# Thirteen more products of ones in TensorE's first waits, in an attention, RWKV and feed-forward kernel

**Trace summary.** How to read it: one execution, slowest core, us unless ns; L and a number is a source line. 1 busy time by engine, 2 the same in 40 slices (tenths; PEclk the granted TensorE clock), 3 DMA queues, 4 the chain that set the end, 5 groups by cost and what they waited for, 6 DMA issues and landing times.

```text
span 250.9 us, 5223 instructions; the slowest of 8 cores (247.7 to 250.9 us)
## 1 busy us (share of the span) xinstructions
PE 226.0 (90%) x1678; PEld 157.7 (63%) x1678; DVE 192.9 (77%) x607; ACT 160.8 (64%) x338; POOL 100.5 (40%) x130
## 2 busy tenths in 40 slices
PE   1787987898999999999989999999999999988687
PEld 0443544555666676757668658666777676777567
DVE  5337894899999999999998995387987888463580
ACT  2047985977946874747585556864695748934564
POOL 3178989476524331221578921300301105331140
PEclk9999997999999999999999999999999999999999
DMA  6561255967691885587630000000000000000001
GB/s 172 173 143 18 58 80 83 132 103 108 72 129 37 103 124 90 108 156 152 84 59 4 0 0 5 1 3 0 3 3 1 3 1 4 0 4 0 0 0 44
DMA packets 8122, 14.18 MB, mean 57 GB/s; under 512 B 1146, under 2 KB 2170, under 8 KB 8090
## 3 DMA queue, kind: packets, MB, share of 16 engines
q1 hardware_dynamic: 7248, 12.26, 29.4%
q10 hardware_dynamic: 576, 1.03, 1.5%
q0 software_dynamic: 272, 0.56, 1.4%
HBM read 4.02 MB, written 0.26 MB: 17 GB/s over the span
## 4 chain that ended last, share of the span: by engine, by line
PE 37%; DVE 19%; issue 4%; SPq 2%; DMA 2%; ACT 1%; POOL 1%; DVEq 0%; POOLq 0%
PE shared L612 9%; PE shared L639 8%; PE shared L590 6%; DVE mx L1033 6%; DVE shared L1030 5%; PE shared L678 3%; PE shared L696 2%; SPq L1344 1%; PE shared L495 1%; PE shared L708 1%; DMA k<-cont 1%; PE shared L648 1%; DVE mx L1030 1%; PE shared L709 1%; PE shared L487 1%
## 5 line engine op out<-in xcount | busy, mean ns | idle before, releaser
L850 ACT ACTIVATE probs<-shared 128x512 f32<-128x512 f32 (+1 forms) x160 | 79.1, 569 | 34.6 <-PE shared L612 18.7
L590 PE MATMUL shared<-k,q 121*128 121x512 f32 (+2 forms) x192 | 62.6, 403 | 5.0 <-issue 3.0
L1030 DVE CUSTOM_DVE_ANT_0 shared<-shared,future_strip 128x128 f32<-128x128 f32 (+3 forms) x128 | 61.3, 500 | 5.5 <-PE shared L590 5.0
L612 PE MATMUL shared<-q,k 123*128 123x256 f32 x320 | 56.2, 299 | 0.6 <-DMA q<-m_parts 0.5
L612 PEld LDWEIGHTS shared<-q,k 123*128 123x128 f32 x320 | 45.6, 189 | 9.2 <-issue 3.4
L1033 DVE TENSOR_REDUCE mx<-shared 128x1 f32<-128x512 f32 x64 | 43.9, 686 | 6.7 <-PE shared L590 6.4
L590 PEld LDWEIGHTS shared<-k,q 121*128 121x128 f32 x192 | 32.7, 191 | 20.5 <-issue 7.9
L1260 POOL TENSOR_SCALAR_AFFINE_SELECT probs<-probs 128x256 f32<-128x256 f32 x48 | 19.9, 427 | 62.7 <-ACT probs L850 62.2
L639 PE MATMUL shared<-probs,v_all 128*32 128x256 f32 (+1 forms) x640 | 38.4, 363 | 0.2
L639 PEld LDWEIGHTS shared<-probs,v_all 128*32 128x32 f32 x640 | 17.1, 109 | 15.7 <-issue 4.5
L1198 POOL TENSOR_TENSOR rstd<-var_eps,half_neg 128x1 f32<-128x1 f32 (+2 forms) x13 | 9.6, 742 | 38.5 <-DVE var_eps L958 38.5
(11 more groups left out here) (149 smaller groups left out, 340.7 us busy)
## 6 DMA issues: line engine op xcount, KB each, us to landing
q<-rope SPq DMA_DIRECT2D x12, 256.0 KB
q<-cont SPq DMA_DIRECT2D x24, 64.0 KB
k<-cont SPq DMA_DIRECT2D x24, 64.0 KB
k<-rope SPq DMA_DIRECT2D x6, 256.0 KB, 6.5
k<-probs SPq DMA_DIRECT2D x6, 256.0 KB, 5.6
table<-rope_table SPq DMA_DIRECT2D x2, 512.0 KB, 6.9
w_early<-early ACTq DMA_DIRECT2D x1, 640.0 KB, 9.0
xs<-x SPq DMA_DIRECT2D x2, 256.0 KB, 4.2
```

The costliest lines, as they stand in the source:

```text
L590: give(nc.tensor.matmul(ps[:, 0:wide], q_stack[i // HB][0:FLAG_ROW + 1, HG * g + h, i % HB * P:(i % HB + 1) * P], k_stack[kh][0:FLAG_ROW + ...
L612: ins = nc.tensor.matmul(ps[:, hh * Q:(hh + 1) * Q], k_stack[j // HB][0:NROW, h, j % HB * P:(j % HB + 1) * P], q_stack[c * Q // H][0:NROW, ...
L850: freed(nc.scalar.activation(dst, src, ACT.Exp, scale=SCALE), "step", n)
L1030: ins = nc.vector.tensor_tensor_reduce(ps, ps, future_strip[:, H - width:H], 1.0, NEVER, ALU.add, ALU.max, accum_out=dst)
```

**Timings so far.**

| what | value |
|---|---|
| time, median of 3 | 253.4 us (252.75 to 263.65) |
| the profiled execution's own time | 252.68 us |
| its span, slowest core (core 4) | 250.9 us |
| spans of the eight cores | 247.7 to 250.9 us |
| mean granted TensorE clock | 0.993 on cores 4 and 6, 1.000 on the others |
| TensorE busy | 226.0 us (90%) |
| VectorE busy | 192.9 us (77%) |
| ScalarE busy | 160.8 us (64%) |
| GpSimd busy | 100.5 us (40%) |

**Reference program.**

```python
x = x + attn(layernorm(x), W_kv, g_kv, W_kdec, W_vdec, W_q, W_qdec, W_krope, W_qrope, W_o)
x = x + ffn(layernorm(x), W1, b1, W2, b2)
x = x + rwkv(layernorm(x), time_decay, time_first, time_mix, Wk, Wv, Wr, Wo)
x = x + ffn(layernorm(x), W1, b1, W2, b2)
...
# the start of attn
kv_c = x @ W_kv
kv_c = kv_c * rsqrt(mean(kv_c * kv_c, axis=-1, keepdims=True) + EPS) * g_kv
q_c = x @ W_q
k_content, v, q_content = heads(kv_c @ W_kdec), heads(kv_c @ W_vdec), heads(q_c @ W_qdec)
k_rope, q_rope = apply_rope(heads(x @ W_krope)), apply_rope(heads(q_c @ W_qrope))
```

**Change tried.** TensorE's table gets 13 more `warm` jobs, all into bank 6, which no other job uses before them: nine ahead of the one that opened the table, which keeps its bank 2, so that ten stand ahead of `turn:pro0` (the transposes of the first block); one right behind those; and two between `qT:0` and `raw:0`. All later `warm` jobs keep their places and banks and get higher numbers. Nothing else changes.

```diff
 PE_TABLE = """
-warm:0@2 turn:pro0@3 kv:0@5 qT:0@4 raw:0@7 warm:1@5 raw:1@3 kvT:0@0 v:0@5 raw:2@1 raw:3@4 turn:pro1@7 content:0:1@0 content:0:0@6 restack:0:0@2
...
+warm:0@6 warm:1@6 warm:2@6 warm:3@6 warm:4@6 warm:5@6 warm:6@6 warm:7@6 warm:8@6 warm:9@6 warm:10@2 turn:pro0@3 warm:11@6 kv:0@5 qT:0@4 warm:12@6
+warm:13@6 raw:0@7 warm:14@5 raw:1@3 kvT:0@0 v:0@5 raw:2@1 raw:3@4 turn:pro1@7 content:0:1@0 content:0:0@6 restack:0:0@2 restack:0:1@7 restack:0:2@3
...
```

More of the change, by code:

```diff
@@ L93 @@
 PE_TABLE = """
-warm:0@2 turn:pro0@3 kv:0@5 qT:0@4 raw:0@7 warm:1@5 raw:1@3 kvT:0@0 v:0@5 raw:2@1 raw:3@4 turn:pro1@7 content:0:1@0 content:0:0@6 restack:0:0@2
-restack:0:1@7 restack:0:2@3 restack:0:3@0 raw:8@2 raw:4@1 kv:1@5 restack:1:0@6 restack:1:1@0 restack:1:2@7 restack:1:3@2 restack:2:0@4 restack:2:1@0
-restack:2:2@6 raw:5@4 raw:9@3 restack:2:3@7 restack:3:0@6 restack:3:1@5 restack:3:2@2 piece:0@1 restack:3:3@7 raw:6@4 piece:1@6 piece:2@3 kvT:1@5
-piece:3@1 qT:1@6 piece:4@3 raw:10@1 piece:5@6 piece:6@3 piece:7@0 v:1@5 piece:8@3 piece:9@1 piece:10@5 restack:4:0@2 restack:4:1@4 piece:11@6
@@ new lines @@
+warm:13@6 raw:0@7 warm:14@5 raw:1@3 kvT:0@0 v:0@5 raw:2@1 raw:3@4 turn:pro1@7 content:0:1@0 content:0:0@6 restack:0:0@2 restack:0:1@7 restack:0:2@3
+restack:0:3@0 raw:8@2 raw:4@1 kv:1@5 restack:1:0@6 restack:1:1@0 restack:1:2@7 restack:1:3@2 restack:2:0@4 restack:2:1@0 restack:2:2@6 raw:5@4 raw:9@3
+restack:2:3@7 restack:3:0@6 restack:3:1@5 restack:3:2@2 piece:0@1 restack:3:3@7 raw:6@4 piece:1@6 piece:2@3 kvT:1@5 piece:3@1 qT:1@6 piece:4@3
+raw:10@1 piece:5@6 piece:6@3 piece:7@0 v:1@5 piece:8@3 piece:9@1 piece:10@5 restack:4:0@2 restack:4:1@4 piece:11@6 piece:12@3 maximum:0@1
@@ new lines @@
+restack:4:2@5 restack:4:3@0 restack:5:0@1 raw:7@2 piece:13@6 raw:11@1 piece:14@5 piece:15@0 restack:5:1@4 restack:5:2@6 piece:16@5 restack:5:3@7
+maximum:1@3 restack:6:0@4 piece:17@5 restack:6:1@3 restack:6:2@6 step:0@5 piece:18@1 raw:12@3 piece:19@7 piece:20@4 piece:21@1 restack:6:3@6
+piece:22@2 step:1@0 piece:23@5 step:2@2 step:3@7 restack:7:0@4 restack:7:1@5 restack:7:2@1 maximum:2@2 piece:24@4 restack:7:3@0 raw:13@6 piece:25@2
+piece:26@3 step:4@1 step:5@0 piece:27@5 piece:28@4 values:0@7 values:1 step:6@2 piece:29@3 piece:30@5 piece:31@4 content:1:1@7 out:0@6 piece:32@3
@@ new lines @@
+piece:33@5 piece:34@4 step:7@1 step:8@0 piece:35@2 piece:36@6 piece:37@3 step:9@5 values:2@4 values:3 piece:38@2 piece:39@0 raw:14@6 maximum:3@2
+step:10@5 piece:40@4 maximum:4@0 step:11@1 piece:41@2 raw:15@5 piece:42@1 content:1:0@0 piece:43@2 step:12@3 piece:44@4 step:13@1 piece:45@6 out:1@2
+step:14@3 step:15@4 piece:46@5 piece:47@1 values:4@6 values:5 values:6@5 maximum:5@4 step:16@1 step:17@6 step:18@7 out:2@3 step:19@4 piece:48@1
+step:20@2 step:21@6 piece:49@3 piece:50@7 values:7 values:8@4 values:9 piece:51@5 piece:52@3 piece:53@0 step:22@6 piece:54@1 step:23@7 step:24@2
@@ new lines @@
+step:25@6 piece:55@3 step:26@5 step:27@7 out:3@2 step:28@0 piece:56@6 values:10 values:11 maximum:6@2 piece:57@5 piece:58@3 piece:59@6 step:29@1
+step:30@7 piece:60@2 piece:61@0 values:12@4 values:13 heads:0@5 step:31@7 piece:62@2 out:4@3 piece:63@0 values:14 values:15 maximum:7@2 step:32@1
+step:33@6 out:5@0 step:34@3 step:35@4 step:36@1 step:37@5 piece:64@0 step:38@6 step:39@7 piece:65@2 piece:66@3 project:0@4 piece:67@0 piece:68@2
+piece:69@5 piece:70@1 piece:71@3 piece:72@6 values:16@0 values:17 values:18 step:40@5 piece:73@2 piece:74@3 step:41@7 step:42@1 piece:75@6 piece:76@4
@@ new lines @@
+piece:77@2 step:43@5 step:44@3 piece:78@6 step:45@7 piece:79@1 step:46@4 step:47@5 values:19 values:20@3 maximum:8@1 piece:80@6 out:6@0 piece:81@2
+piece:82@7 piece:83@4 piece:84@1 values:21 values:22 values:23 piece:85@6 out:7@4 piece:86@5 piece:87@6 piece:88@1 heads:1@0 step:48@4 step:49@5
+step:50@3 step:51@2 project:1@0 step:52@7 step:53@5 piece:89@3 piece:90@4 step:54@1 step:55@6 piece:91@7 piece:92@2 piece:93@3 step:56@5 piece:94@4
+values:24@1 values:25 values:26 step:57@6 piece:95@5 piece:96@2 step:58@7 step:59@6 maximum:9@3 values:27 values:28 values:29 abs_sum@2 piece:97@7
@@ new lines @@
+piece:98@1 turn:ffn1_0@6 piece:99@0 piece:100@4 piece:101@2 piece:102@1 piece:103@7 piece:104@6 step:60@0 step:61@3 step:62@4 step:63@5 step:64@1
+piece:105@2 piece:106@0 piece:107@7 piece:108@3 step:65@6 step:66@4 step:67@2 piece:109@5 step:68@0 piece:110@1 piece:111@7 values:30@6 values:31
+values:32 maximum:10@7 step:69@5 piece:112@1 step:70@0 step:71@4 out:8@3 piece:113@7 piece:114@2 piece:115@5 piece:116@0 piece:117@1 piece:118@4
+values:33 values:34 values:35 step:72@3 piece:119@5 step:73@1 piece:120@6 step:74@2 piece:121@0 step:75@7 step:76@3 out:9@5 piece:122@1 step:77@0
@@ new lines @@
+piece:123@4 piece:124@6 step:78@2 step:79@5 step:80@7 piece:125@1 piece:126@3 piece:127@0 piece:128@4 piece:129@2 values:36@6 values:37 values:38
+values:39 piece:130@7 step:81@3 piece:131@2 piece:132@0 piece:133@4 step:82@5 hidden:0:1:0@7 piece:134@1 piece:135@3 hidden:0:1:1@2 piece:136@0
+piece:137@1 hidden:0:1:2@5 piece:138@3 piece:139@4 piece:140@0 piece:141@7 ffn_bias:0:1@2 step:83@3 maximum:11@5 piece:142@4 piece:143@1
+hidden:0:1:3@0 ffn_out:0:1 step:84@5 step:85@3 step:86@1 step:87@7 step:88@4 step:89@2 values:40 values:41 values:42@0 maximum:12@5 step:90@3
@@ new lines @@
+step:91@1 step:92@7 step:93@4 values:43 values:44 values:45 out:10@6 step:94@5 step:95@4 turn:rwkv_0@1 step:96@2 step:97@5 step:98@4 step:99@7
+piece:144@6 piece:145@3 values:46 values:47 values:48@5 step:100@1 step:101@3 piece:146@2 piece:147@4 step:102@0 step:103@6 piece:148@1 piece:149@7
+out:11@3 piece:150@2 piece:151@0 values:49 values:50 values:51 piece:152@3 step:104@4 step:105@2 piece:153@6 step:106@0 piece:154@1 piece:155@3
+heads:2@4 step:107@6 rv:0@7 piece:156@4 piece:157@3 step:108@0 piece:158@1 piece:159@6 rk:0@2 step:109@4 step:110@1 maximum:13@3 project:2@0
@@ new lines @@
+piece:160@6 values:52 values:53 values:54 step:111@3 piece:161@2 piece:162@4 piece:163@1 step:112@0 step:113@6 step:114@3 step:115@7 step:116@2
+step:117@4 step:118@0 piece:164@6 step:119@1 turn:ffn1_1@3 values:55 values:56@7 piece:165@6 piece:166@3 piece:167@4 hidden:1:1:0@2 piece:168@5
+piece:169@6 piece:170@0 ffn_bias:1:1@1 hidden:1:1:1@3 hidden:1:1:2@4 hidden:1:1:3@5 piece:171@2 piece:172@6 step:120@4 piece:173@0 piece:174@3
+piece:175@5 ffn_out:1:1 step:121@6 step:122@3 step:123@0 maximum:14@4 step:124@5 step:125@2 values:57 values:58 values:59 values:60 out:12@1
@@ new lines @@
+step:126@4 step:127@0 step:128@3 step:129@5 turn:rwkv_1@6 step:130@2 piece:176@4 piece:177@1 piece:178@0 piece:179@3 values:61 values:62 values:63
+piece:180@4 piece:181@0 piece:182@5 step:131@6 step:132@3 step:133@2 step:134@4 piece:183@1 piece:184@0 piece:185@6 piece:186@7 values:64@5 values:65
+step:135@0 piece:187@2 piece:188@4 piece:189@1 step:136@6 step:137@3 step:138@7 step:139@0 piece:190@2 piece:191@6 rk:1@4 step:140@1 step:141@7
+step:142@2 maximum:15@3 values:66 values:67 values:68 step:143@6 rv:1@0 out:13@2 values:69 values:70 values:71 step:144@3 step:145@0 step:146@6
@@ new lines @@
+step:147@5 step:148@1 step:149@7 step:150@4 step:151@3 step:152@0 values:72@2 values:73 rr:1@5 step:153@6 step:154@4 step:155@3 step:156@1 step:157@0
+out:14@7 values:74 values:75 values:76 step:158@4 step:159@3 rwkv_out:1@1 values:77 values:78 values:79 out:15@4 warm:15@6 heads:3@5 warm:16@6
+warm:17@1 warm:18@6 project:3@7 warm:19@5 warm:20@6 warm:21@4 warm:22@6 warm:23@4 warm:24@7 ffn_bias:2:1@1 ffn_bias:3:1@0 warm:25@3 warm:26@4
+turn:ffn2_1@2 turn:ffn1_2@4 turn:ffn1_3@2 hidden:2:1:0@4 hidden:3:1:0@5 hidden:2:1:1@2 hidden:3:1:1@3 hidden:2:1:2@7 hidden:3:1:2@6 hidden:2:1:3@4
@@ L142 @@
+hidden:3:1:3@2 ffn_out:2:1 ffn_out:3:1 ffn_bias:1:2@5 warm:27@1 turn:rwkv_2@1 rk:2@3 turn:rwkv_3@7 warm:28@1 rv:2@2 rk:3@3 warm:29@0 rv:3@2 rr:3@3
+rr:2@2 hidden:1:2:0@2 hidden:1:2:1@4 rwkv_out:2@3 hidden:1:2:2@0 hidden:1:2:3@7 rwkv_out:3@2 ffn_out:1:2 ffn_bias:2:2@7 turn:ffn2_2@2 turn:ffn2_3@0
+ffn_bias:3:2@6 hidden:2:2:0@4 hidden:3:2:0@5 hidden:2:2:1@0 hidden:3:2:1@1 hidden:2:2:2@3 hidden:3:2:2@2 hidden:2:2:3@4 hidden:3:2:3@5 ffn_out:2:2
+ffn_out:3:2 warm:30@0 warm:31@5 warm:32@4 warm:33@1
 """
```

**Effect.** About level: a run takes 0.46% more time than it did.

The changed kernel took 253.72 us (median of 20 runs, 252.96 to 255.12), the kernel before 252.74 us (median of 20 runs). The ratio is 1.0046, with a 95% interval of 1.0037 to 1.0055: slower by about 1.2 us by the ratio, and by 0.98 us by the two medians. Runs in which the cores of a die ran at a lower clock and took some per cent longer (one of the kernel before, 263.65 us) are left out of every ratio. The 13 new products stand in this way: ten, and not nine, ahead of the first transposes, so that eleven stand there with the one of before; one behind those transposes; and two ahead of the first raw rope product.

A forecast was written before the change was run, and what follows sets the result against it. The start was taken as bounded by GpSimd's wait for the rope table and VectorE's normalisation, not TensorE. With 0 us added and 0 to 0.5 us removed against 253.4 us, it predicted 253.0 us, 251.4 to 254.8 us 8 times in 10.

The forecast's parts named there:

- 0 to 0.5 us removed: Whole kernel: the summed saving expected from the change, against 253.4 us before, with 0 us added by TensorE.
- The other three fall into waits: TensorE's start: the three products not ahead of the transposes fill waits for ScalarE's copy and for the weights.
- 0 us added by TensorE: Sum of the forecast: the 13 products of ones lengthen the kernel by 0 us.
- The start is bounded elsewhere: First 15 us: GpSimd's rope table wait (14.88 us), then VectorE's normalisation (18.06 us), set the first rotation at 20.16 us.
- The normalisation's 2.18 us: VectorE, second block: normalisation starts at 18.06 us, lasts 2.18 us, and the first rotation follows right behind at 20.16 us.
- The rates and the end of the products ahead: TensorE's start: early products take about twice the later time; ten end near 6 us, before the transposes at 7.21 us.
- they might bring the high rate forward: TensorE's start: if so, transposes give back 0.5 us, first latent products some 0.9 of 1.88 us, those behind more.
- TensorE was to be 2 to 3 us ahead: TensorE at 15 us: possible lead if the fast rate came forward, with almost nothing of it reaching the end.
- The worst case named, a late rope table: GpSimd asks for head picks over 1 us earlier, competing with the rope table; 1.2 us late would give 254.6 us.

**Why the prediction was wrong.**

The main cause: two of the 13 products were put ahead of the first raw rope product, where TensorE had no wait. There they ran at the low rate (1.2 GHz) and delayed that product by 0.7 to 0.8 us in every core (2.6 to 2.7 us behind the query latent's product, 1.9 us before), and with it the transposes of the key and value latent and ScalarE's copy of them.

That the place of these products costs is shown by the times. With the two alone the kernel took 253.62 us against 252.77 us, a ratio of 1.0026 (95% interval 1.0006 to 1.0046). With these and the one behind the first transposes, and none of the ten ahead, the ratio was 1.0029 (1.0019 to 1.0039). With only the ten ahead it was 1.0006 (0.9995 to 1.0017). All 13 and two more in that place gave 1.0054 (1.0035 to 1.0073), and the same 15 with the four moved behind the latent's transposes 0.9997 (0.9984 to 1.0010). The whole change gave 1.0046 (1.0037 to 1.0055). One run is open: the 13 with only the two moved behind those transposes gave 1.0026 (1.0000 to 1.0052).

The spans of the single cores say the same. The slowest core is an even one in every run, and these are the means over all even cores and runs:

| kernel | even cores, us | kernel before, beside it |
|---|---|---|
| the whole change | 251.27 | 250.36 to 250.54 in three series |
| the two alone | 251.45 | 250.54 |
| the three later ones alone | 251.24 | 250.45 |
| the ten ahead alone | 250.57 | 250.45 |
| four in the place of the two | 251.29 | 250.45 |
| the same with the four moved | 250.33 | 250.36 |
| all 13, with only the two moved | 250.92 | 250.54 |

So the two products cost the even cores 0.8 to 0.9 us in the mean, about what they take at the low rate. Two things are not shown. One is why four in that place cost the even cores in the mean no more than two do (251.29 us, of seven runs); only the slowest core lies further above the mean there, by 0.92 us. The other is how the delay goes on from the copy to the end, which is seen in one execution of each kernel alone. The first score of the even cores came at 39.08 us in the mean before, 38.81 us with the ten alone and 38.67 us with the four moved, but at 39.43 us with the two alone, 39.30 us with the three and 39.60 us with four in their place. That fits the order of the times, though the differences to before are smaller than 0.8 us. With only the two moved it was 39.51 us, and with the whole change 39.08 us in the mean, as before, but 40.26 us in its slowest core (39.19 us before). In that core the delay can be followed from the copy to the end; how the others lose 0.8 us in the mean of all runs, no trace shows whole.

- **The forecast time, 253.0 us in a range of 251.4 to 254.8 us.** The measured 253.72 us lies within, and within 2%. The direction, 0 to 0.5 us removed, was wrong: 1.2 us were added by the ratio. That the number was so near is in part luck: it started from 253.4 us, the median of three runs, where 20 runs of the kernel before gave 252.74 us.
- **"The other three fall into waits": this step failed.** It is true of one, which took a part of the 0.78 us for which TensorE waited for ScalarE. It is false of the two ahead of the raw rope product. The trace of before showed the query latent's product from 10.96 us for 1.97 us and the raw rope product at 12.86 us right behind it: no wait, neither for ScalarE nor for the weights. At the low rate TensorE itself was late. "0 us added by TensorE" should have been up to 0.8 us, twice one product's 0.4 us.
- **"The start is bounded elsewhere": read from one core.** The prediction said that the second block's normalisation, and not TensorE, sets the first rotation. In the profiled execution of before that held in cores 0, 2 and 4. In cores 1, 3, 5, 6 and 7 the rotation waited for ScalarE's copy, and so for TensorE. The odd ones of these ended at least 2.5 us ahead of the slowest core (248.4 us or less against 250.9 us), but core 6 took 250.6 us. Timeline of core 6 of the kernel before, a wait of 0.69 us:

```profile
17.67 0.68 ACT L798 ACTIVATE kv_latent<-shared,consts 32x512 f32<-32x512 f32 x1 [3.43 <-PE shared L519]
17.90 1.11 DVE L968 TENSOR_SCALAR xn<-xs,mv,rstd 128x128 f32<-128x128 f32 x4 [2.25 <-POOL rstd L1198]
...
19.70 0.69 DVE L1003 TENSOR_TENSOR rope_f<-shared,table 128x512 f32<-128x512 f32 x1 [0.69 <-ACT rope_f L823]
```

- **The normalisation's 2.18 us were taken as fixed.** Here in core 6, and in the odd cores (1.11 to 1.12 us), it took half of that. It is long only where GpSimd's first rotation product starts within it.
- **The rates and the end of the products ahead** came out as said. The transposes took 1.15 to 1.16 us in all cores of the kernel before, and those of the second block 0.60 to 0.66 us, and the eleven products were over at 6.12 us at the latest, ahead of the transposes. That they might bring the high rate forward was half right. It came in seven of eight cores, but it fell again at 7.7 to 10.1 us, after TensorE had been idle for 1.0 to 2.3 us ahead of the transposes. TensorE was to be 2 to 3 us ahead; with the ten alone the copy of the key and value latent came 9.26 us after the first transpose, against 9.62 us before (means of eight cores), and in the even cores, which set the time, 9.34 us against 9.36 us: nothing.
- **The worst case named, a late rope table,** did not happen: the row transfers that wait for it began at 14.83 us against 14.88 us in the slowest core, and there GpSimd asked for the table of head picks at 14.05 us, later than the 13.26 us of before.
- **The mean of eight cores hides the loss.** With the whole change ScalarE's copy came 9.55 us after the first transpose in the mean of the eight, no later than before (9.62 us). In the four even cores, which set the time, it came at 9.64 us against 9.36 us; with the two alone at 9.94 us, with the ten alone at 9.34 us and with the four moved at 9.27 us. The largest value, 10.74 us, belonged to the slowest core, the one in which the clock had not risen early.

The granted clock falls once more between 38 and 45 us, in cores 2, 4 and 6 after the change and in cores 4 and 6 before, behind a wait of 2.4 us. Over 23 runs of the kernel before, 72 of 92 spans of even cores had a mean clock below 1, and they were 0.8 us longer than the rest (250.62 against 249.83 us). This is a small part of the loss at most. With the three later ones alone 46 of 48 such spans had it; by the same 0.8 us the greater share is worth some 0.1 us (an estimate). Compared among spans that had it, the three alone took 251.31 us against 250.62 us, and the two alone 251.50 us against 250.79 us, still 0.7 us more.

The ratios do not add up exactly: 0.06% for the ten and 0.29% for the three, against 0.46% for all, with intervals of about 0.1% to each side. In the means of the even cores they do: 0.12 us and 0.79 us, against 0.82 us for all, each above the same series of before (250.45 us). What differs is how far the slowest core lies above that mean: 0.80 us with the whole change, 0.55 us with the ten, 0.37 us with the three, and 0.50 to 0.66 us before. In 8 of the 80 even spans of the whole change the mean clock was 0.973, the lowest seen, and these took 252.42 us against 251.26 us for the 53 at 0.980; with the ten alone none of 48 had it. So the remainder goes with a wider spread of the cores; why some keep the low rate longer stays open.

**What to carry to other kernels.**

Work without a reader is free only where the engine's own row has an idle time in front of it, at the rate at which it runs there; look for the bracket in the row behind the place, and put it behind what other engines wait for. Ten products in an early gap raised TensorE's clock, but it fell again before the latent products, and the time stayed the same (ratio 1.0006), with idle time left behind them; whether filling that time too would help was not tried. Where the slowest of eight cores sets the time, look at what ends a wait in every core, since a small shift can turn another chain into the last one.

**What the runs showed of the hardware.**

The granted clock in the profile reads 1.00 from the start until its first recorded change, although TensorE then runs at the low rate: in the kernel before four transposes took 1.15 us at 7.21 us with a granted clock of 1.00, and the same four for the second block 0.66 us at 20.89 us, also with 1.00. There the durations tell the rate, not that row.

An earlier start of GpSimd can make VectorE later. Timeline of core 2 of the kernel before:

```profile
16.57 0.68 ACT L798 ACTIVATE kv_latent<-shared,consts 32x512 f32<-32x512 f32 x1 [2.71 <-PE shared L519]
...
18.04 2.18 DVE L968 TENSOR_SCALAR xn<-xs,mv,rstd 128x128 f32<-128x128 f32 x4 [2.77 <-POOL rstd L1198]
18.61 1.27 POOL L1210 TENSOR_TENSOR rope_f<-rope_f,table 128x512 f32<-128x512 f32 x1 [0.61 <-ACT rope_f L823]
...
20.14 1.27 DVE L1003 TENSOR_TENSOR rope_f<-shared,table 128x512 f32<-128x512 f32 x2
```

And of core 2 of the changed kernel:

```profile
16.96 0.68 ACT L799 ACTIVATE kv_latent<-shared,consts 32x512 f32<-32x512 f32 x1 [3.09 <-PE shared L520]
...
17.75 1.12 DVE L969 TENSOR_SCALAR xn<-xs,mv,rstd 128x128 f32<-128x128 f32 x4 [2.47 <-POOL rstd L1199]
...
18.98 0.69 DVE L1004 TENSOR_TENSOR rope_f<-shared,table 128x512 f32<-128x512 f32 x1
19.00 1.27 POOL L1211 TENSOR_TENSOR rope_f<-rope_f,table 128x512 f32<-128x512 f32 x1 [1.28 <-ACT rope_f L824]
```

The copy came 0.39 us later, yet the rotation began 1.16 us earlier. Before, GpSimd's product of 1.27 us began within VectorE's normalisation, which took 2.18 us; after, it began behind it, and the same four instructions took 1.12 us. The first score gained half of the rotation's 1.16 us (38.53 us against 39.12 us), as GpSimd's next product needs both the rotation and GpSimd's own first one, which was 0.39 us later. The Trainium skill, page SBUF — State Buffer, section SBUF: two separate sides, says of the port pair that VectorE and GpSimd share, for VectorE's instructions in a mode that uses both of its ports, that whichever engine starts first gets it for the whole instruction and the other fully blocks. By that rule the trace agrees, with 1.06 us lost to an instruction of 1.27 us; that these normalisations run in such a mode is not shown. So an earlier copy need not bring an earlier rotation; no run tried one by itself.
